# One mask product per group, other positions for copies, ranks and loads, and idle transposes ahead of the first tile, in an attention and expert kernel

### What is the reference?

```python
x = x + cross_attention(ctx, layernorm(x), lens, pt, W_a, W_c)
x = x + moe(layernorm(x), W_gate, W_in, b_in, W_out, b_out)

def cross_attention(enc, dec, src_len, p_t, W_a, W_c):      # 32 batches, 128 x 128 each
    mask = (idx < max(p_t - 16, 0)) | (idx > min(p_t + 16, src_len))
    score = where(mask, -1e9, einsum('nqh,hk,nlk->nql', dec, W_a, enc))
    align = softmax(score, axis=2) * exp(-(idx - p_t) ** 2 / 128)
    context = einsum('nql,nlh->nqh', align, enc)
    return tanh(concat([context, dec], axis=2) @ W_c.T)

def moe(x, ...):                                            # 4096 tokens, 8 experts, 2 per token
    top_w, top_idx = top_k(x @ W_gate, 2); top_w = softmax(top_w)
    h = gelu(x @ W_in[e] + b_in[e]); y = h @ W_out[e] + b_out[e]
    return sum over the token's two experts of top_w * y
```

### Which lines change?

The mask enters the scores of a group by one product of 512 columns, ahead of the four score products, in place of four products of 128 columns. Its right operand holds each batch's mask on a diagonal; POOL computes it per group (mask_rows). POOL's copies are split otherwise around the `rstd2` operations. The statistics of the first layernorm move ahead by one group. The gate of the last group writes bank 7, no longer waits for the ranks and stands ahead of rank(4); the steps behind it move by one or two tiles. PE makes 24 transposes of the identity ahead of the first tile. yb gets a buffer for every group (8 in place of 5); its first loads stand at tile 63 in place of 66, and the combining begins at iteration 55 in place of 61.

```diff
--- before.py
+++ after.py
@@ -47,7 +47,7 @@
 T0, T3 = GF * GB * K + E, GC * GB * K + E
 KINDS = 5
 UN = 12
-EARLY = 66
+EARLY = 63
 UY = 40
 NX = 6
 WPC = 4
@@ -77,7 +77,6 @@
         p_xnT, p_V, p_S, p_alT, p_O, p_xmT = bank[1], bank[2], bank[4], bank[5], bank[6], bank[7]
         p_binT = bank[7]
 
-        p_log = bank[3][:, 0:GB * E]
         p_rank = bank[3][:, P:P + 9 * E].rearrange("p (n e) -> p n e", e=E)
         p_tid, p_eid = bank[3][:, 256:256 + T], bank[3][:, 384:384 + T]
         p_H = [bank[0], bank[1]]
@@ -106,6 +105,7 @@
         below, dist, dist2 = sb("below", [NB, P]), sb("dist", [NB, P]), sb("dist2", [NB, P])
         above = sb("above", [NB, P])
         mask, gauss = sb("mask", [NB, P], BF16), sb("gauss", [NB, P])
+        block_m = sb("block_m", [NB, NB, P], BF16)
 
         xs = sb("xs", [P, NB, P])
         enc = sb("enc", [P, 2, GB, P])
@@ -148,7 +148,7 @@
         hid = [sb(f"hid{i}", [P, MC, P]) for i in range(3)]
         ys = [sb(f"ys{i}", [P, P]) for i in range(UY)]
         dst = [sb(f"dst{i}", [P, 1], U32) for i in range(UY)]
-        yb = sb("yb", [P, GF, GB * K, P])
+        yb = sb("yb", [P, NG, GB * K, P])
 
         s_par, s_wg, s_win, s_wst, s_wo = sem("s_par"), sem("s_wg"), sem("s_win"), sem("s_wst"), sem("s_wo")
         s_x = [sem(f"s_x{a}") for a in range(2)]
@@ -162,9 +162,9 @@
         s_yb = [sem(f"s_yb{g}") for g in range(NG)]
         s_out = sem("s_out")
 
-        s_cst, s_id, s_fil = sem("s_cst"), sem("s_id"), sem("s_fil")
+        s_cst, s_id, s_fil, s_idb = sem("s_cst"), sem("s_id"), sem("s_fil"), sem("s_idb")
         s_w1, s_w2, s_w3, s_g = sem("s_w1"), sem("s_w2"), sem("s_w3"), sem("s_g")
-        s_mask = sem("s_mask")
+        s_mask, s_blk = sem("s_mask"), sem("s_blk")
         s_wT, s_wTc, s_bT, s_bTc = sem("s_wT"), sem("s_wTc"), sem("s_bT"), sem("s_bTc")
         names = ("st1 mv1 ve1 rs1 nb1 xn st2 mv2 ve2 rs2 xm Tenc encc Txn xnc G Gc V Vc S nmx exp rinv al "
                  "Tal alc O tanh x1 Txm xmc gate logc").split()
@@ -190,6 +190,10 @@
 
         def p_xT(t):
             return bank[2 if t < LONE or t % 2 == 0 else 5][:, 0:P]
+
+        def p_logit(g):
+
+            return bank[3 if g < NG - 1 else 7][:, 0:GB * E]
 
         def p_Y(t):
             return bank[4 if t < LONE or t % 2 == 0 else 6][:, 0:P]
@@ -306,7 +310,7 @@
             ev = eout.rearrange("(p n) d -> p n d", p=P)
 
             def load_y(g):
-                sp.dma_start(yb[:, g % GF], ev[:, GB * K * g:GB * K * (g + 1), :]).then_inc(s_yb[g], 16)
+                sp.dma_start(yb[:, g], ev[:, GB * K * g:GB * K * (g + 1), :]).then_inc(s_yb[g], 16)
 
             def store_out(g0, g1):
                 sp.dma_start(ov[:, GB * g0:GB * g1, :], xs[:, GB * g0:GB * g1, :]).then_inc(s_out, 16)
@@ -318,7 +322,7 @@
             for t in range(T2, T):
                 if t == EARLY:
                     wait_stores(T0)
-                if t >= EARLY:
+                if EARLY <= t < EARLY + GF:
                     load_y(t - EARLY)
                 load_tile(t)
             sp.wait_ge(s_f, 3)
@@ -352,7 +356,7 @@
             g.affine_select(out=tri[:, :], in_=tri[:, :], compare_op=ALU.is_gt, fill=0.0,
                             base=0, pattern=[[1, P]], channel_multiplier=-1).then_inc(s_id, 1)
             pool.wait_ge(s_id, 3)
-            g.tensor_copy(ident_b[:, :], ident[0:NB, 0:NB]).then_inc(s_id, 1)
+            g.tensor_copy(ident_b[:, :], ident[0:NB, 0:NB]).then_inc(s_idb, 1)
             g.memset(ones_b[:, :], 1.0).then_inc(s_cst, 1)
             g.memset(ones40[:, :], 1.0).then_inc(s_cst, 1)
             g.iota(each[:, :], [[1, E]], base=0, channel_multiplier=0, **exact).then_inc(s_cst, 1)
@@ -381,6 +385,14 @@
                 pool.wait_ge(q["ve2"], gr + 1)
                 g.tensor_tensor(rs2[:, gr % 2], ve2[:, gr % 2], mhalf[:, 0:GB], ALU.pow).then_inc(q["rs2"], 1)
 
+            def mask_rows(gr):
+
+                pool.wait_ge(s_mask, 1)
+                pool.wait_ge(s_idb, 1)
+                n = slice(GB * gr, GB * (gr + 1))
+                g.tensor_tensor(block_m[:, n, :], mask[:, :].unsqueeze(1).to_broadcast([NB, GB, P]),
+                                ident_b[:, n].unsqueeze(2).to_broadcast([NB, GB, P]), ALU.mult).then_inc(s_blk, 1)
+
             def scatter(c, i0, i1):
 
                 lo, hi = CHUNKS[c]
@@ -406,27 +418,37 @@
                 g.tensor_tensor(xg, xg, part[:, DB:GB, :], ALU.add).then_inc(s_sum, 1)
 
             rstd1(0, 1)
+            mask_rows(0)
             rstd1(1, 2)
-            rstd1(2, 4)
-            rstd1(4, 6)
+            mask_rows(1)
+            rstd1(2, 3)
+            mask_rows(2)
+            rstd1(3, 5)
+            mask_rows(3)
+            mask_rows(4)
+            rstd1(5, 7)
             rstd2(0)
-            rstd1(6, 8)
+            mask_rows(5)
+            rstd1(7, 8)
+            mask_rows(6)
+            mask_rows(7)
             rstd2(1)
             scatter(0, 0, 4)
             rstd2(2)
             scatter(0, 4, 8)
             scatter(1, 0, 1)
             rstd2(3)
-            scatter(1, 1, 6)
+            scatter(1, 1, 7)
             rstd2(4)
-            scatter(1, 6, 8)
-            scatter(2, 0, 3)
+            scatter(1, 7, 8)
+            scatter(2, 0, 4)
             rstd2(5)
-            scatter(2, 3, 8)
+            scatter(2, 4, 8)
+            scatter(3, 0, 2)
             rstd2(6)
-            scatter(3, 0, 6)
+            scatter(3, 2, 8)
             rstd2(7)
-            scatter(3, 6, 16)
+            scatter(3, 8, 16)
             scatter(4, 0, 16)
             scatter(5, 0, 8)
             for t in range(T):
@@ -474,7 +496,7 @@
 
             def logit_copy(g):
                 act.wait_ge(q["gate"], g + 1)
-                sc.activation(logits[:, GB * g:GB * (g + 1), :], p_log.rearrange("p (b e) -> p b e", b=GB),
+                sc.activation(logits[:, GB * g:GB * (g + 1), :], p_logit(g).rearrange("p (b e) -> p b e", b=GB),
                               ACT.Copy).then_inc(q["logc"], 1)
 
             def step(st):
@@ -546,9 +568,9 @@
                     tanhs(NG - 1)
                     token_copy(NG - 2)
                     logit_copy(NG - 2)
-                elif t == 4:
+                elif t == 5:
                     token_copy(NG - 1)
-                elif t == 6:
+                elif t == 7:
                     logit_copy(NG - 1)
                 elif t == 24:
                     act.wait_ge(s_md, NC)
@@ -558,7 +580,7 @@
             act.wait_ge(s_yb[GC], 16)
             for b in range(DB, GB):
                 n = GB * GC + b
-                ins = sc.activation(part[:, b, :], yb[:, GC % GF, K * b + 1, :], ACT.Copy, scale=wt[:, 1, n:n + 1])
+                ins = sc.activation(part[:, b, :], yb[:, GC, K * b + 1, :], ACT.Copy, scale=wt[:, 1, n:n + 1])
             ins.then_inc(s_ft, 1)
 
         @block.vector
@@ -624,13 +646,13 @@
                 v.tensor_reduce(nmax[:, a, :], p_S[:, :].rearrange("p (b l) -> p b l", b=GB), AX, ALU.max,
                                 negate=True).then_inc(q["nmx"], 1)
                 if st < 3:
-                    stats1(2 * st + 2)
+                    stats1(2 * st + 3)
                 if st in RANKS:
                     place(RANKS[st])
                 if g2 >= 0:
                     norm2(g2)
-                if st < 3:
-                    stats1(2 * st + 3)
+                if st < 2:
+                    stats1(2 * st + 4)
                 if st == 6:
                     spread(0, T1, 1)
                 dve.wait_ge(q["exp"], st + 1)
@@ -794,6 +816,7 @@
             window()
             stats1(1)
             shift1(1)
+            stats1(2)
             for st in range(NG):
                 step(st)
 
@@ -812,7 +835,7 @@
 
             def add_y(g, j, b):
                 n = GB * g + b
-                return v.scalar_tensor_tensor(xs[:, n, :], yb[:, g % GF, K * b + j, :], wt[:, j, n:n + 1], xs[:, n, :],
+                return v.scalar_tensor_tensor(xs[:, n, :], yb[:, g, K * b + j, :], wt[:, j, n:n + 1], xs[:, n, :],
                                               ALU.mult, ALU.add)
 
             def combine(i):
@@ -832,7 +855,7 @@
             norm2(NG - 2)
             dve.wait_ge(s_bout, 16)
 
-            CB_FROM = 61
+            CB_FROM = 55
             done = 0
             for u in range(T + 3):
                 if u >= 3:
@@ -866,28 +889,28 @@
                     pick(5)
                     find(5)
                 elif u == 10:
+                    mark(5)
+                elif u == 11:
                     plan_c()
-                elif u == 11:
-                    mark(5)
                 elif u == 12:
                     spread(T1, T2, 2)
+                elif u == 14:
+                    place(5)
                 elif u == 15:
-                    place(5)
+                    plan_end()
                 elif u == 16:
-                    plan_end()
-                elif u == 17:
```

(45 more changed lines are left out.)

### What did one profiled run look like?

How to read it: one execution, slowest core, us unless ns; L and a number is a source line. 1 busy time by engine, 2 the same in 40 slices (tenths; PEclk the granted TensorE clock), 3 DMA queues, 4 the chain that set the end, 5 groups by cost and what they waited for, 6 DMA issues and landing times.

```text
span 260.1 us, 7301 instructions
## 1 busy us (share of the span) xinstructions
PE 220.4 (85%) x1771; PEld 203.3 (78%) x1771; DVE 159.3 (61%) x731; ACT 153.2 (59%) x526; POOL 152.4 (59%) x180
## 2 busy tenths in 40 slices
PE   6789999999996689879999999999999999992000
PEld 6468777877775689779999999999999999992000
DVE  3359898678689548736476454544545447769540
ACT  2859867767746455355766767676776767660010
POOL 6122146754665747767777777777777777555010
PEclk9999999999999799979999999999999999999555
DMA  5683755876311442111444334322323287015940
GB/s 166 166 260 94 221 129 174 285 138 176 109 43 44 104 106 77 52 54 53 109 125 118 117 103 117 95 84 84 95 84 92 66 270 289 14 33 139 289 137 0
DMA packets 36808, 31.94 MB, mean 123 GB/s; under 512 B 4561, under 2 KB 31507, under 8 KB 36768
## 3 DMA queue, kind: packets, MB, share of 16 engines
q1 hardware_dynamic: 32448, 22.95, 32.2%
q0 software_dynamic: 4320, 8.53, 9.6%
HBM read 20.22 MB, written 11.70 MB: 123 GB/s over the span
## 4 chain that ended last, share of the span: by engine, by line
PE 71%; ACT 6%; DVE 6%; DMA 5%; POOL 3%; issue 3%; DVEq 1%; SPq 0%; ACTq 0%; POOLq 0%
PE bank L1061 24%; PE bank L1073 23%; PE bank L955 4%; PE bank L1054 3%; PE bank L968 3%; PE bank L937 3%; PE bank L987 2%; DMA eout<-ys,dst 2%; PE bank L969 2%; PE bank L922 2%; PE bank L942 2%; DMA yb<-eout 2%; ACT alT L448 2%; POOL slots L392 2%; PE bank L954 1%
## 5 line engine op out<-in xcount | busy, mean ns | idle before, releaser
L532 ACT ACTIVATE hid<-bank,binT 128x128 f32<-128x128 f32 x284 | 81.4, 369 | 42.5 <-PE bank L1061 42.0
L399 POOL DMA_INDIRECT eout<-ys,dst x71 | 70.2, 989 | 26.9 <-issue 12.5
L1061 PE MATMUL bank<-xT,wi_t 128*128 128x128 f32 x568 | 77.0, 280 | 0.9 <-ACT xT L522 0.9
L392 POOL DMA_INDIRECT slots<-rows,slot x64 | 63.0, 985 | 22.2 <-issue 17.7
L1073 PE MATMUL bank<-wo,hid 128*128 x568 | 75.9, 277 | 0.1
L1061 PEld LDWEIGHTS bank<-xT,wi_t 128*128 128x128 f32 x568 | 70.7, 196 | 1.1 <-ACT xT L522 1.1
L1073 PEld LDWEIGHTS bank<-wo,hid 128*128 128x128 f32 x568 | 69.5, 193 | 0.6 <-issue 0.5
L803 DVE TENSOR_TENSOR ys<-bank,boutb 128x128 f32<-128x128 f32 x71 | 20.7, 292 | 38.9 <-PE bank L1073 36.6
L789 DVE COPY wi_t<-wi 128x512 f32 x71 | 31.5, 443 | 21.0 <-issue 15.0
L1054 PE MATMUL bank<-ident,xin 128*128 128x128 f32 x71 | 19.9, 281 | 3.3 <-DMA xin<-slots 2.9
L522 ACT ACTIVATE xT<-bank 128x128 f32<-128x128 f32 x71 | 20.9, 294 | 2.1 <-PE bank L1054 2.1
(11 more groups left out here) (138 smaller groups left out, 269.4 us busy)
## 6 DMA issues: line engine op xcount, KB each, us to landing
xin<-slots SPq DMA_DIRECT2D x71, 66.0 KB, 2.5
yb<-eout SPq DMA_DIRECT2D x8, 512.0 KB, 6.2
xs<-in_x SPq DMA_DIRECT2D x8, 256.0 KB, 3.2
enc<-in_ctx SPq DMA_DIRECT2D x8, 256.0 KB, 3.7
gs<-gauss_d SPq DMA_DIRECT2D x8, 256.0 KB, 4.8
wi<-in_w_in SPq DMA_DIRECT2D x4, 512.0 KB, 6.2
wo<-in_w_out SPq DMA_DIRECT2D x4, 512.0 KB, 7.6
eout<-ys,dst POOLq DMA_INDIRECT x71, 2.4
```

The lines of the kernel that those rows point to most:

```text
L392: g.indirect_dma_start(slots, bass.IndirectOffsetOnAxis(ap=slot[:, n, j:j + 1], axis=0), rows[:, n, :], None).then_inc(s_scat[c], 16)
L399: g.indirect_dma_start(eout, bass.IndirectOffsetOnAxis(ap=dst[a][:, :], axis=0), ys[a][:, :], None, bounds_check=NROWS - 1, oob_is_err=Fal ...
L532: ins = sc.activation(hid[t % 3][:, c, :], p_H[t % 2][:, c * P:(c + 1) * P], ACT.Gelu, bias=binT[:, bass.ds(ev * MC + c, 1)])
L1061: ins = mm(p_H[t % 2][:, c * P:(c + 1) * P], wi_t[t % 3][:, c * P:(c + 1) * P], xT[t % 2][:, :], start=True, stop=True)
```

### How long did it take before?

| what | value |
|---|---|
| median of 3 runs | 261.56 us (261.25 to 263.1) |
| the profiled execution | 261.81 us, span 260.1 us |
| busy, share of the span | PE 85%, DVE 61%, ACT 59%, POOL 59% |
| granted TensorE clock, mean | 0.948 |
| first up product of tile 0 in the chain | 87.53 us |
| last down product in the chain ends | 234.16 us |
| last yb load in the chain | 244.31 to 248.67 us |
| indirect copy and store on POOL, mean | 985 ns and 989 ns |
| GB/s in the slices of 6.5 us from 201.6 us on | 66, 270, 289, 14 |

### Faster or slower?

Faster: a run takes 0.66% less time than it did.

| | before | after |
|---|---|---|
| median of 20 runs | 261.22 us | 259.8 us |
| ratio to before, 95% interval | | 0.9934 [0.9915, 0.9953] |
| span of the profiled execution | 260.1 us | 258.1 us |
| first up product in the chain | 87.53 us | 84.81 us |
| up product of tile 5, of tile 10 | 101.90, 117.62 us | 98.24, 109.41 us |

The change makes the kernel 0.7% faster; 253 us was forecast. In the kernel after, line 974 is the mask product, 979 the score products, 1086 and 1098 the up and down products, 826 the bias, 838 the combining, 404 the copy, 411 the store, 1079 the transpose of a tile and 1013 the gate; lines 666, 720, 732 and 797 are DVE's weighted softmax, counts, slots and tile table.

A forecast was written before the change was run, and what follows sets the result against it. PE was taken to bound the group stage, with DVE nearly as full. From 261.6 us, 4 us for PE ending earlier and 4 us at the end gave 253 us, range 245 to 257.5; without the yb wait about 245.

The forecast's parts named there:

- The group stage: Steps before the first tile: about 1.0 us less PE work a group, 0.8 us a step, about 6 us by first tile.
- one copy fewer: Between the statistics of group 5 and the first tile: one copy fewer gives 1.3 us.
- The clock at the first tiles: At the first tiles: the idle transposes should keep the clock up, about 1.5 us.
- The last gate: In the early tiles: the new gate doesn't wait for ranks, taking about 4 us more off PE's path.
- The wait for yb: At iteration 55: first yb near 202 us, DVE wants it near 191; PE waits some 7 us, clock loss behind.
- The end: At the kernel's end: combining earlier moves other loads and stores ahead of the last store, about 4 us.
- PE's lead: At the end of PE's work: PE ends about 4 us earlier, not 13, because of the yb wait.

### Why was the prediction wrong?

The forecast was a gain of 8 us, put as 253 us (261.6 less 4 less 4 is 253.6); the median fell by 1.4 us (261.22 to 259.8) and the span by 2.0 us. The main cause of so small a gain is the combining at iteration 55. DVE stands in the wait for the first yb from 197.2 to 206.2 us, PE stands 6.7 us behind it, and its next products take 2.6 us longer at half clock: 9.3 us, against the 8.2 us by which PE had come ahead. With the combining alone put back to 61 the kernel took 256.1 us, 0.976 of the time before, and PE ended 8.0 us earlier. With the early combining, its loads at tile 63 and its buffers added to the kernel before, that kernel took 263.7 us, 1.007 of before. This wait was forecast, at about its length. What the forecast of 253 us had wrong is how far ahead PE and POOL would be when they came to it.

- **The group stage, the step that failed.** The prediction gave 0.8 us to every step, 6 us by the first tile, and 1.3 us to one copy fewer ahead of it. The first up product came 2.7 us earlier (84.8 beside 87.5 us), not 7.3. The second layernorm of group 5, ahead of the copies, came only 1.8 us earlier (POOL takes the power that it needs at 73.02 beside 74.81 us); the last of these copies came 3.1 us earlier, so the 1.3 us for a copy did arrive there. The saving on PE was sized well (0.9 us a step), but the prediction itself said that DVE was nearly as full and still let the saving pass in every step. It passed where DVE had slack, in steps 3 and 4 (8.97 and 8.83 us in place of 9.73). In step 2 (9.69 in place of 9.82) and in steps 5 and 6 (9.50 and 9.92 in place of 9.65 and 10.29) it mostly didn't: there DVE starts a step without waiting for PE. Ahead of step 2 nothing was gained: PE, which before waited for no DVE operation in the group stage, waited 2.5 us for the first weighted softmax and then ran at half clock for a part of step 1. Taking PE's mask product out as well brought 0.5 us of 1.3 from step 2 to group 5's second layernorm, and nothing in steps 2, 5 and 6. So it is shown that DVE's list, with 0.6 and 1.8 us of waits for ACT in steps 5 and 6, and not PE sets the length of those three. What made DVE late in step 0 is open: with its first statistics in the old order the first up product came at 85.3 us, no earlier.
- **The clock at the first tiles.** Forecast 1.5 us. The lead grew from 2.7 to 3.5 us by tile 2 (95.54 to 92.04). Taking the 24 transposes out, with the combining put back, let the granted clock fall to 0.54 and 0.61 in the two windows from 84 to 92 us, where it is 1.00 with them, and set tile 2 back by 1.9 us; the timed ratios don't resolve it. By the Trainium skill, "TensorE: Matmul & The Clock Gate", Part 1 on the clock gate, half rate is the array's default state and activity releases it. The traces agree: the low clock follows a wait of PE of 3.1 us, and is not there where the idle transposes fill that time.
- **The last gate.** Forecast about 4 us. Between tiles 5 and 10 the lead grew from 3.7 to 8.2 us, 4.5 us, and the hole of PE and ACT at 108 to 116 us is gone. The size held; that the gate's place did it is read from the trace, as no run put it back alone.
- **The wait for yb.** Forecast: the first yb at 202 us, wanted at 191, PE standing some 7 us with a clock loss behind it. Measured: there at 206.2, wanted at 197.2, PE standing 6.7 us. The length held; both moments came late. The prediction had POOL's copies some 9 us earlier. The 40th came 6.0 us earlier, but the next one waited 4.1 us (before 1.5) for the slots of groups 5 and 6, which DVE writes in iteration 8, when the gate had not yet helped and the tiles were only some 3.7 us ahead. So POOL's 48th store came 3.2 us earlier. From the first yb to the end of PE's products it is 30.9 us here, and 30.2 us in the kernel before with the early combining: with the combining at 55, POOL's lead decides when PE ends, and PE's own is spent in the wait. By the Trainium skill, "Trainium Architecture — The Big Picture", Inside one NeuronCore, engines run their own instruction streams and meet only through semaphores. The trace agrees: from 200 to 204 us POOL was busy with stores for 3.1 us and PE for 0.6, while on DVE the bias stood behind the wait.
- **The end.** Forecast 4 us; from the last bias to the last addition it went from 13.66 to 10.65 us, 3.0 us. The last store took 3.07 us in place of 5.77. With the combining back at 61 the end was 13.95 us again.

In sum, PE's lead was 8.2 us in place of 13, the wait with its clock loss took 9.3 us in place of 9, and the end gave 3 us in place of 4. Most of the miss is the 4.6 us that the group stage fell short of its 7.3.

### What carries over to other kernels?

Here work taken off a nearly full engine was worth its size only in the steps where the next engine had slack: ask it step by step, not by the mean busy share. Before a consumer's first wait moves ahead in an in-order list, compare when it will get there with when its producer will be done, on the new schedule; an operation that can wait should stand where its data already is, as here six iterations later (no place between the two was tried, and the later one gives up the 3 us at the end). One change can hold a gain and a loss that nearly cancel, so undo the suspicious part alone before judging the rest.

### What did the runs show of the hardware?

A wait of PE cost more than its length here: behind 6.7 us of standing, three groups of four products and a transpose took 5.4 us in place of 2.8, with a granted clock of 0.50 in the window from 208 to 212 us. Even the 1.5 us that PE stood ahead of the last gate in the kernel before, and the 0.9 us soon after, went with a clock of 0.71 in the window from 112 to 116 us. The same last indirect store took 3.1 us with the yb and output transfers of the first groups moved ahead, and 5.6 to 6.0 us among them.
